# A windowed-attention block with its stages put into another order on every engine

**Trace summary.** One profiled execution on the slowest core, in us unless ns is written; L12 is line 12 of the kernel. 1 busy time (PEld: TensorE's weight loads), 2 busy tenths in 40 slices (PEclk: granted clock), 3 DMA queues, 4 the chain that ended last, 5 costly groups with the idle time before them and its releaser, 6 DMA issues.

```text
span 2737.1 us, 146144 instructions
## 1 busy us (share of the span) xinstructions
PE 2700.9 (99%) x64394; PEld 2453.3 (90%) x64394; DVE 2190.3 (80%) x6028; ACT 1932.4 (71%) x4357; POOL 2101.4 (77%) x2059
## 2 busy tenths in 40 slices
PE   7999999999999999999999999999999999999997
PEld 5899999999999999999999999999999999999996
DVE  4888888888888888788878888888888888888875
ACT  3777777777777777777777777777777777777774
POOL 4777787777778777777777787778777777877774
PEclk9999999999999999999999999999999999999998
DMA  1000000000000000000000000000000000000000
GB/s 28 17 19 17 19 19 17 17 19 19 17 19 19 17 17 19 19 17 17 19 19 17 19 19 17 17 19 19 17 18 20 17 17 19 19 17 17 21 15 11
DMA packets 31706, 49.13 MB, mean 18 GB/s; under 512 B 5555, under 2 KB 30981, under 8 KB 31077
## 3 DMA queue, kind: packets, MB, share of 16 engines
q1 hardware_dynamic: 30740, 39.34, 4.9%
q10 hardware_dynamic: 336, 0.44, 0.1%
HBM read 20.51 MB, written 19.27 MB: 15 GB/s over the span
## 4 chain that ended last, share of the span: by engine, by line
PE 98%; DVE 1%; SPq 0%; ACT 0%; issue 0%; POOL 0%; DMA 0%; DVEq 0%; ACTq 0%
PE qk_ps L802 18%; PE pT_ps L913 14%; PE s_ps L899 13%; PE o_ps L931 11%; PE v_ps L802 11%; PE up_ps L880 10%; PE o_ps L944 10%; PE up_ps L802 9%; PE v_ps L852 2%; PE qk_ps L812 2%; SPq L238 0%; DMA x_in<-in_x 0%; SPq L250 0%; DVE gT L719 0%; DVE h_arg L708 0%
## 5 line engine op out<-in xcount | busy, mean ns | idle before, releaser
L376 POOL TENSOR_TENSOR s_sb<-s_sb,s_max 113x588 f32<-113x588 f32 x512 | 601.0, 1174 | 314.3 <-DVE s_max L642 297.0
L383 POOL TENSOR_TENSOR probs<-s_sb,s_rec 113x588 f32<-113x588 f32 x512 | 601.7, 1175 | 113.8 <-DVE s_rec L655 100.4
L472 ACT ACTIVATE pT<-pT_ps 113x294 f32<-113x294 f32 x1024 | 421.9, 412 | 130.3 <-PE pT_ps L913 129.8
L913 PE MATMUL pT_ps<-ident,probs 113*113 113x113 f32 x3072 | 510.1, 275 | 0.5 <-ACT pT L472 0.3
L634 DVE TENSOR_TENSOR s_sb<-s_ps,bias_sb 113x588 f32<-113x588 f32 x512 | 391.3, 764 | 138.4 <-PE s_ps L899 138.4
L913 PEld LDWEIGHTS pT_ps<-ident,probs 113*113 113x113 f32 x3072 | 414.0, 178 | 29.8 <-ACT pT L472 0.6
L899 PEld LDWEIGHTS s_ps<-k_sb,q_sb 32*49 32x49 f32 x24576 | 329.4, 121 | 91.5 <-issue 68.3
L446 ACT ACTIVATE q_sb<-qk_ps 128x400 f32<-128x400 f32 x384 | 194.7, 507 | 301.2 <-PE qk_ps L802 286.9
L648 DVE TENSOR_REDUCE s_sum<-s_sb 113x12 f32<-113x588 f32 x512 | 388.2, 758 | 20.6 <-ACT s_sb L463 20.6
L899 PE MATMUL s_ps<-k_sb,q_sb 32*49 32x49 f32 x24576 | 393.7, 207 | 0.0
L642 DVE TENSOR_REDUCE s_max<-s_sb 113x12 f32<-113x588 f32 x512 | 379.9, 742 | 0.1
(11 more groups left out here) (74 smaller groups left out, 5376.2 us busy)
## 6 DMA issues: line engine op xcount, KB each, us to landing
x_in<-in_x SPq DMA_DIRECT2D x128, 147.0 KB
out<-x SPq DMA_DIRECT2D x128, 147.0 KB
wqkv_raw<-in_w_qkv ACTq DMA_DIRECT2D x1, 432.0 KB, 5.3
w_raw<-in_w_mlp SPq DMA_DIRECT2D x2, 144.0 KB
bias_sb<-in_mask SPq DMA_DIRECT2D x1, 173.0 KB
wout_sb<-in_w_out SPq DMA_DIRECT2D x1, 144.0 KB
pos_sb<-in_pos_emb SPq DMA_DIRECT2D x7, 1.3 KB
ident<-in_identity SPq DMA_DIRECT2D x1, 64.0 KB, 2.3
```

The lines of the kernel that those rows point to most:

```text
L376: eng.tensor_tensor(at, at, s_max[:, p].unsqueeze(2).broadcast_to([SPAN, HEADS, TOK]), ALU.subtract).then_inc(shifted, 1)
L383: eng.tensor_tensor(probs[:, p].rearrange("q h w j -> q (h w) j")[:, :, 0:TOK], s_sb[:, p].rearrange("q b c (w j) -> q (b c w) j", w=2), s ...
L472: eng.activation(pT[:, p % 2, CH * half:CH * half + CH].rearrange("q c h i -> q (c h) i"), pT_ps[0:SPAN, 0:CH * 128].rearrange("q (c i) -> ...
L913: last = eng.transpose(pT_ps[0:SPAN, 128 * j:128 * j + SPAN], probs[:, p, CH * half + j].rearrange("q w j -> q (w j)")[:, 0:SPAN], ident[0 ...
```

**Timings so far.**

- median of three runs: 2740.3 us (2738.58 to 2741.93)
- the profiled execution's own time: 2738.89 us
- its span in the trace: 2737.1 us
- busy: TensorE, VectorE, GpSimd, ScalarE: 99%, 80%, 77%, 71%
- share of TensorE in the chain that ended last: 98%
- granted TensorE clock, mean: 0.997
- `add_bias`, L634 DVE, mean of one: 764 ns
- `gelu`, L719 DVE, mean of one: 563 ns
- `center` L303, `scale` L307 POOL, one: 0.83 us each
- `rstd_2`, L357 POOL, one: 1.02 us

**Computes.**

```python
# x: 16 images of 56 x 56 tokens x 96 channels, float32
x = x + roll(window_attention(roll(ln(x))))     # windows of 7x7, 12 heads of 32
h = ln(x, ln2_g, ln2_b)
h = gelu(h @ w_mlp1 + b_mlp1) @ w_mlp2 + b_mlp2  # 96 -> 384 -> 96
return x + h

def window_attention(x, w_qkv, pos_emb, w_out, b_out):
    q, k, v = split(x @ w_qkv, 3)                # 96 -> 3 x 384
    dots = einsum('bhwid,bhwjd->bhwij', q, k) * 32 ** -0.5
    attn = softmax(dots + position_bias + shift_masks)
    return einsum('bhwij,bhwjd->bhwid', attn, v) @ w_out + b_out
```

**Patch.** Only the order of the calls inside `step(s)` is changed, on GpSimd, ScalarE, VectorE and TensorE, and with it which step of the list a stage stands in (`transpose_probs(s, 0, 0)` at the end of one step becomes `transpose_probs(s - 1, 0, 0)` inside the next). No instruction, tile or buffer is added or taken away. The first lines of ScalarE's part are shown, the other parts are whole.

```diff
@@ -386,23 +386,23 @@
 
             def step(s):
                 divide(s - 1, 2)
+                bias_x(s)
+                divide(s - 1, 3)
+                center_1(s + 1)
                 bias_x1(s - 2)
+                rstd_1(s + 1)
                 scale_1(s + 1)
-                divide(s - 1, 3)
                 if s.is_block(0):
                     fill_rest()
                 subtract_max(s, 0)
                 subtract_max(s, 1)
                 divide(s, 0)
-                bias_x(s)
-                center_1(s + 2)
+                subtract_max(s, 2)
                 divide(s, 1)
-                subtract_max(s, 2)
                 center_2(s - 1)
                 rstd_2(s - 1)
                 scale_2(s - 1)
                 subtract_max(s, 3)
-                rstd_1(s + 2)
 
             run_steps(eng, step)
@@ -497,42 +497,42 @@
                    .then_inc(tanh_ready, 1)
 
             def step(s):
-                take_qk(s, 0)
+                take_qk(s, 1)
                 take_pT(s - 1, 0, 0)
                 take_oT(s - 2, 3)
-                square(s - 3, 2)
-                take_qk(s, 1)
+                tanh(s - 3, 2)
                 take_pT(s - 1, 0, 1)
                 take_v(s - 1, 3)
-                tanh(s - 3, 2)
...
@@ -728,53 +728,53 @@
                 eng.tensor_tensor(at, up_ps[0:ROWS, 0:PAIRS * DIM], at, ALU.add).then_inc(result_ready, 1)
 
             def step(s):
-                statistics1(s + 2)
+                variance2(s - 2)
+                softmax_sum(s - 1, 2)
                 maximum(s - 1, 3)
                 result(s - 3)
                 reciprocal(s - 1, 2)
+                await_statistics1(s + 1)
                 if (s - 2).is_block(0):
                     w1_lower()
                 h2T_lower(s - 2)
+                aggregate1(s + 1)
+                softmax_sum(s - 1, 3)
+                variance1(s + 1)
+                if (s + 1).is_block(0):
+                    split_wqkv()
+                reciprocal(s - 1, 3)
                 residual(s - 1, 0)
-                softmax_sum(s - 1, 3)
-                reciprocal(s - 1, 3)
+                tanh_argument(s - 2, 0)
+                statistics1(s + 2)
+                gelu(s - 2, 0)
                 if s.is_block(0):
                     add_pos()
                     scale_w1()
                 add_bias(s, 0)
-                tanh_argument(s - 2, 0)
+                statistics2(s - 1, 0)
                 maximum(s, 0)
-                gelu(s - 2, 0)
+                tanh_argument(s - 2, 1)
                 add_bias(s, 1)
-                statistics2(s - 1, 0)
                 residual(s - 1, 1)
                 maximum(s, 1)
+                gelu(s - 2, 1)
+                hT_lower(s + 1)
                 softmax_sum(s, 0)
-                tanh_argument(s - 2, 1)
                 reciprocal(s, 0)
-                await_statistics1(s + 2)
-                hT_lower(s + 1)
-                aggregate1(s + 2)
-                gelu(s - 2, 1)
+                statistics2(s - 1, 1)
+                add_bias(s, 2)
                 residual(s - 1, 2)
-                add_bias(s, 2)
                 softmax_sum(s, 1)
-                reciprocal(s, 1)
                 maximum(s, 2)
                 tanh_argument(s - 2, 2)
-                statistics2(s - 1, 1)
+                reciprocal(s, 1)
+                gelu(s - 2, 2)
                 residual(s - 1, 3)
                 statistics2(s - 1, 2)
-                variance1(s + 2)
-                if (s + 2).is_block(0):
-                    split_wqkv()
                 statistics2(s - 1, 3)
                 await_statistics2(s - 1)
-                gelu(s - 2, 2)
+                add_bias(s, 3)
                 aggregate2(s - 1)
-                variance2(s - 1)
-                add_bias(s, 3)
-                softmax_sum(s, 2)
 
             run_steps(eng, step)
@@ -946,44 +946,44 @@
                 last.then_inc(proj_made, 1)
 
             def step(s):
+                transpose_probs(s - 2, 3, 0)
+                scores(s - 1, 1)
+                project(s - 2, 1)
+                v_pair(s - 1, 3)
+                hT_block(s)
+                probs_times_v(s - 2, 2)
+                scores(s - 1, 2)
+                transpose_probs(s - 2, 3, 1)
+                qk_chunk(s, 0)
+                project(s - 2, 2)
+                up_chunk(s - 3, 2)
                 qk_chunk(s, 1)
+                transpose_probs(s - 1, 0, 0)
+                probs_times_v(s - 2, 3)
+                scores(s - 1, 3)
                 transpose_probs(s - 1, 0, 1)
                 project(s - 2, 3)
                 qk_chunk(s, 2)
-                scores(s - 1, 3)
                 probs_times_v(s - 1, 0)
+                transpose_probs(s - 1, 1, 0)
                 qk_chunk(s, 3)
                 down_block(s - 3)
+                h2T_block(s - 2)
+                project(s - 1, 0)
+                transpose_probs(s - 1, 1, 1)
                 qk_chunk(s, 4)
-                h2T_block(s - 2)
-                transpose_probs(s - 1, 1, 0)
-                project(s - 1, 0)
-                qk_chunk(s, 5)
-                transpose_probs(s - 1, 1, 1)
                 v_pair(s, 0)
                 up_chunk(s - 2, 0)
+                qk_chunk(s, 5)
+                v_pair(s, 1)
+                transpose_probs(s - 1, 2, 0)
+                probs_times_v(s - 1, 1)
                 if s.is_block(0):
                     pos_and_w1_row()
                 scores(s, 0)
-                transpose_probs(s - 1, 2, 0)
-                v_pair(s, 1)
-                probs_times_v(s - 1, 1)
                 transpose_probs(s - 1, 2, 1)
-                scores(s, 1)
+                up_chunk(s - 2, 1)
                 v_pair(s, 2)
-                project(s - 1, 1)
-                transpose_probs(s - 1, 3, 0)
-                up_chunk(s - 2, 1)
-                v_pair(s, 3)
-                hT_block(s + 1)
-                probs_times_v(s - 1, 2)
-                scores(s, 2)
-                transpose_probs(s - 1, 3, 1)
-                project(s - 1, 2)
-                qk_chunk(s + 1, 0)
-                transpose_probs(s, 0, 0)
-                probs_times_v(s - 1, 3)
-                up_chunk(s - 2, 2)
 
             run_steps(eng, step)
```

More of the change, by code:

```diff
@@ L499, in step @@
             def step(s):
-                take_qk(s, 0)
+                take_qk(s, 1)
                 take_pT(s - 1, 0, 0)
                 take_oT(s - 2, 3)
-                square(s - 3, 2)
-                take_qk(s, 1)
+                tanh(s - 3, 2)
                 take_pT(s - 1, 0, 1)
                 take_v(s - 1, 3)
-                tanh(s - 3, 2)
                 take_qk(s, 2)
                 exponential(s - 1, 2)
+                take_pT(s - 1, 1, 0)
                 take_oT(s - 1, 0)
                 take_qk(s, 3)
-                take_qk(s, 4)
                 if (s - 2).is_block(0):
@@ L515, in step @@
                 h2T_upper(s - 2)
-                take_pT(s - 1, 1, 0)
                 exponential(s - 1, 3)
-                take_qk(s, 5)
                 take_pT(s - 1, 1, 1)
+                take_qk(s, 4)
                 take_v(s, 0)
                 square(s - 2, 0)
+                take_qk(s, 5)
+                tanh(s - 2, 0)
                 take_pT(s - 1, 2, 0)
+                take_oT(s - 1, 1)
                 take_v(s, 1)
-                take_oT(s - 1, 1)
-                tanh(s - 2, 0)
                 take_pT(s - 1, 2, 1)
+                square(s - 2, 1)
                 take_v(s, 2)
+                take_pT(s - 1, 3, 0)
+                tanh(s - 2, 1)
+                hT_upper(s + 1)
                 exponential(s, 0)
-                square(s - 2, 1)
-                take_pT(s - 1, 3, 0)
-                hT_upper(s + 1)
                 take_oT(s - 1, 2)
-                tanh(s - 2, 1)
+                exponential(s, 1)
                 take_pT(s - 1, 3, 1)
-                exponential(s, 1)
+                take_qk(s + 1, 0)
+                square(s - 2, 2)
             run_steps(eng, step)
```

**Predicted.** TensorE, 99% busy, was taken to bound the kernel. 2740 - 19 (shapes) - 13 (old wait) + 51 (wait ahead of `h2T_block`) = 2759 us; predicted 2757 us, 8 times in 10 between 2710 and 2785 us.

**Effect.** New time over old: 1.0155, so slower.

The changed kernel takes 2781.58 us (median of four runs, 2780.56 to 2783.83) where the kernel before takes 2740.02 us (now four runs too, 2738.58 to 2741.93): a ratio of 1.0155, 95% interval 1.0143 to 1.0167. It is 41.6 us slower, where 17 us had been forecast. The mean granted TensorE clock was 0.997 in both profiled executions, so the clock has no part in it.

What follows compares the result with a forecast made beforehand.

Steps and rivals of the forecast that it cites:

- The main cause, and the step that named it: TensorE ahead of `h2T_block`: 4.8 us remain for a 5.2 us chain, so it waits about 0.4 us a step, 51 us.
- All other hand-overs that I followed still fit: Other hand-overs to TensorE: all those followed still fit, some by only 0.1 to 0.3 us; no loss counted.
- The credit for an old wait: Last `probs_times_v` on TensorE: its wait for the residual may go, about 0.1 us a step, 13 us gained.
- Shapes: Seams between tile shapes on TensorE: about 2.1 us a step before, 1.95 after; 0.15 us a step, 19 us gained.

**Why the prediction was right or wrong.**

**The main cause, and the step that named it: right.** The changed kernel is 41.6 us slower because TensorE now waits ahead of `h2T_block`, 0.32 us in an average step, for layer norm 2. The prediction said that the new order leaves TensorE 4.8 us between the fourth projection and `h2T_block` for a chain of 5.2 us (residual, statistics, aggregates, center, rstd, scale), and that TensorE would wait. TensorE's work in that stretch came to 4.88 us (measured with the wait gone), the chain took 5.23 us, and the wait, short of full in the first 45 steps, comes to 41 us in 127 steps. That it is the main cause was tried: with VectorE's aggregates and variance put ahead of `add_bias`, and nothing changed on TensorE, the changed kernel fell from 2781.6 to 2735.4 us, and the wait was gone. The opposite edit in the old kernel, `add_bias` ahead of the aggregates, cost 28 us (2767.1 against 2738.7). The forecast for the wait was 51 us: it reached 0.38 us in a step of the later half, but only 0.20 us in steps 5 to 45, where other stops delayed TensorE inside the same gap and took the wait's place in part.

**"All other hand-overs that I followed still fit": wrong, and the largest single part of the miss.** The sum held nothing for any other hand-over, and the one right behind cost 15 us. The new order also shortened TensorE's work from `h2T_block` to the next `v_pair`, from 2.00 to 1.75 us (1.91 less the two waits of 0.12 and 0.04). That `v_pair` writes the bank that holds `h2T_block`'s result, which ScalarE and VectorE must empty first. In the changed kernel `h2T_block` started at 1408.62, VectorE ended its part at 1410.38, and the `v_pair` started at 1410.53, 1.91 us later. This costs 0.12 us a step, 15 us. With the aggregates first and one more projection (0.5 us) moved out of this stretch on TensorE, the distance stayed at 1.88 us and the kernel took 2798.6 us, 63 us more than without that move: nothing was left there. The two chains follow each other, and curing the first did not cure the second: with the aggregates first the distance still was 1.87 us on average.

**The credit for an old wait: wrong.** The prediction gave back 0.1 us a step, 13 us, for a wait of the last `probs_times_v`. It had been read in one step, as a stage of 0.93 us where others take 0.67. Timeline of TensorE in the kernel before, that stage, and its last three matmuls when the view begins in its midst:

```profile
1401.64 0.93 PE L931 MATMUL o_ps<-pT,v_sb 49*32 49x49 f32 x48
```
```profile
1402.29 0.27 PE L931 MATMUL o_ps<-pT,v_sb 49*32 49x49 f32 x3
```

The matmul ahead of these three started at 1402.08, 0.21 us earlier, where neighbours usually are 0.01 us apart. So most of the 0.26 us was a stop in the middle of the stage, of the kind told below, and no wait for the residual. Over all steps of the kernel before, everything that this stage lost comes to 0.02 us a step, 3 us. Half of the steps in the trace took 20.84 us; the one that was read took 21.1.

**Shapes: right in sum.** 19 us were forecast from counting the seams between stages of different tile shapes, and the stages without waits came down from 20.82 to 20.65 us a step, 22 us. That all changes of shape cost about as much was not so: in the kernel before, a transpose took 0.39 us from start to start with `probs_times_v` behind it and 0.23 us with a `v_pair` behind it. That the total came so close is in part luck. The Trainium skill's "TensorEngine Tiling (Array Packing)", section Key Properties, says that a change of the tiling mode drains TensorE; the rows agree that a seam costs something, about 0.08 us where a wide matmul follows small ones, but no run here shows that a drain is what it pays for.

**Not foreseen: stops at fixed places of the instruction stream.** In 24 of the steps 1 to 40 TensorE stopped in the middle of a `probs_times_v`, for up to 0.7 us; with smaller losses elsewhere it comes to 0.08 us a step more than before, 10 us. No semaphore is waited for in these stops. Rows are in the section below.

Sum of what was read: 2740 - 22 + 41 + 15 + 10 = 2784 us, and 1 us less because the first `down_block` started at 90.4 instead of 91.7 us: 2783, against 2781.6 measured. The prediction's own sum was 2759 us. The 24 us between them are 15 for the second hand-over, 13 for the credit and 10 for the stops, less 10 for the first wait, 3 for the shapes and 1 for the start.

**What to carry to other kernels.**

When a new order is to be judged on the engine that sets the time, list for each stage of it the chain through the other engines that must be done by then, and compare its length with the work left between. A full chain is worth more than the seams saved: here 22 us of shapes were won and 56 us of waits were made by two hand-overs. Ahead of a chain that is as long as its gap, put the chain's own small instructions (aggregates of 0.37 us) before a long one that can come later (`add_bias`, 0.76 us): that one move brought the changed kernel from 2781.6 to 2735.4 us. And read a wait over many steps before counting on it: one step of the trace had 0.26 us of it, the average step 0.02.

**What was not expected of the hardware.**

TensorE can stop at fixed places of its instruction stream. Timeline of TensorE in the changed kernel: `probs_times_v`, 48 matmuls, in steps 4, 29 and 37; x is the number of matmuls ahead of and behind the stop, "issue" means that nothing in the profile was waited for.

```profile
194.45 0.40 PE L931 MATMUL o_ps<-pT,v_sb 49*32 49x49 f32 x29
195.13 0.36 PE L931 MATMUL o_ps<-pT,v_sb 49*32 49x49 f32 x19 [0.28 <-issue]
...
724.70 0.61 PE L931 MATMUL o_ps<-pT,v_sb 49*32 49x49 f32 x42
725.79 0.28 PE L931 MATMUL o_ps<-pT,v_sb 49*32 49x49 f32 x6 [0.48 <-issue]
...
895.51 0.65 PE L931 MATMUL o_ps<-pT,v_sb 49*32 49x49 f32 x46
896.59 0.27 PE L931 MATMUL o_ps<-pT,v_sb 49*32 49x49 f32 x2 [0.43 <-issue]
```

The place moves through the stage by half a matmul a step (29, 42, 46), and the stops end when it leaves the stage, after step 40. Counted over all that the trace holds of TensorE (128,788 matmuls and weight loads, and 2,182 semaphore and drain instructions) it is instruction 193 or 194 of each 256, in the kernel before as well, where it met another `probs_times_v` in steps 47 to 62 and cost less. The queue of instructions carried 511 packets of 16,384 bytes for these 130,970 instructions, one for about 256, and each of the stops ended 1.2 to 1.6 us after a packet had landed and 2.2 to 3.0 us after it had started. With 420 instructions added at the start of TensorE's stream, the stops left these steps and came up in others, in `scores` and behind it. The Trainium skill's "Advanced Engine Details and Errata", section ISA Cache, says that instructions come in cache lines of 16 KB, 256 instructions; the packets and the step of 256 agree with it. So it is shown that the stops go with the place in the stream and not with the data. That TensorE then waits for a load is inferred from the packets, and that it happens where small matmuls (32 or 49 rows, 48 of them with their weight loads in 0.6 to 0.7 us) use up the instructions faster than they are loaded was read from the places of the stops; neither was tried by itself.
